# Three places for one-hot rows, MLP terms dealt evenly over the product batches, and layer 3 behind the next first picks in a DLRM tower

### What does this kernel compute?

```python
e = jnp.stack([tbl_0[ids[:, 0]], ..., tbl_25[ids[:, 25]]], axis=1)     # (2048, 26, 128)
c = jnp.concatenate([e, r_dense_x[:, None, :]], axis=1)               # 27 features of 128
interact = jnp.einsum('bfd,bgd->bfg', c, c)
z = interact[:, triu_i, triu_j]                                       # 351 pairs, k=1
h = jnp.concatenate([z, r_dense_x], axis=1)                           # (2048, 479)
h = jnp.maximum(h @ W_top1 + b_top1, 0.0)                             # 512
h = jnp.maximum(h @ W_top2 + b_top2, 0.0)                             # 256
y = h @ W_top3                                                        # (2048, 1), float32
```

### What does the change do?

The one-hot rows get three equal places of 8 chunks, taken in turn. VectorE makes three tables of the next block ahead instead of two, with the relu remainders of layer 1 between them. On TensorE the first pick of the next block is moved to the end of the block, in front of layer 3 of the block before, and the 24 terms of layers 1 and 2 go three at a time in front of each of the eight product batches, in place of whole layer-1 units in front of the first four batches and layer-2 units in front of the fifth and sixth. SyncE loads the ids of three late tables, not two, ahead of the exchange through DRAM. To make room, `z` lies where `h1_hi` lies, `h2` and the terms of layer 3 where `h1_lo` lies, and `zc` under the staging of the first loads; the waits follow from that.

```diff
@@ -17,6 +17,7 @@
 FIRST = [sum(CHUNKS[:j]) for j in range(NT + 1)]
 KCH = FIRST[NT]
 WIDE = 4
+SLOTS = 3
 GATHERED = [f for f in range(26) if f not in RESIDENT]
 NG = len(GATHERED)
...
@@ -73,18 +74,21 @@
         idb = sb("idb", [P, IDB, C], i32)
         tab_hi = sb("tab_hi", [P, KCH, D], f32r)
         tab_lo = sb("tab_lo", [P, KCH, D], f32r)
-        onehot = sb("onehot", [P, 18, C], f32r)
+        onehot = sb("onehot", [P, SLOTS * 8, C], f32r)
         rows = sb("rows", [P, TL, NG, D])
         dense_x = sb("dense_x", [P, C])
         et = sb("et", [P, TL, P // 2, F, 2])
+
+        shared = nc.sbuf_base
         zc = sb("zc", [P, F, TL * G])
-
-        shared = nc.sbuf_base
-        z = sb("z", [P, ZC, C])
         z_hi, z_lo = (sb(n, [P, ZC, C], f32r) for n in ("z_hi", "z_lo"))
+        h1_place = nc.sbuf_base
         h1_hi, h1_lo = (sb(n, [P, H1 // P, C], f32r) for n in ("h1_hi", "h1_lo"))
-        h2 = sb("h2", [P, H2 // P, C])
-        terms_hi, terms_lo = (sb(n, [P, C], f32r) for n in ("terms_hi", "terms_lo"))
+        z = nc.alloc_sbuf_tensor_at("z", [P, ZC, C], fp32, offset=h1_place)
+        late_place = h1_place + H1 // P * C * 4
+        h2 = nc.alloc_sbuf_tensor_at("h2", [P, H2 // P, C], fp32, offset=late_place)
+        terms_hi, terms_lo = (nc.alloc_sbuf_tensor_at(n, [P, C], f32r, offset=late_place + (H2 // P + k) * C * 4)
+                              for k, n in enumerate(("terms_hi", "terms_lo")))
         stage = nc.alloc_sbuf_tensor_at("stage", [P, STAGES, UNIT], fp32, offset=shared)
         dense_hi, dense_lo = (sb(n, [P, C], f32r) for n in ("dense_hi", "dense_lo"))
...
@@ -118,14 +122,21 @@
 
         def unit_slots(i):
             j, c, n = TABLE_UNITS[i]
-            first = 16 if c else 8 * (j % 2)
+            first = 8 * ((j + (1 if c else 0)) % SLOTS)
             return onehot[0:ROWS, first:first + n, :]
 
         def unit_used_before(b, i):
 
-            if i >= 2 and i < NT:
-                return b * NU + i - 1
-            return (b - 1) * NU + (i if i >= NT else NT - 2 + i) + 1
+            j, c, n = TABLE_UNITS[i]
+            earlier = [k for k in range(i) if unit_slots_first(k) == unit_slots_first(i)]
+            if earlier:
+                return b * NU + earlier[-1] + 1
+            last = [k for k in range(NU) if unit_slots_first(k) == unit_slots_first(i)][-1]
+            return (b - 1) * NU + last + 1
+
+        def unit_slots_first(i):
+            j, c, n = TABLE_UNITS[i]
+            return (j + (1 if c else 0)) % SLOTS
 
         def feature(t, slot, n=1):
...
@@ -256,7 +267,7 @@
                     sp.wait_ge(bias_row_ready, 2)
                 else:
 
-                    sp.wait_ge(z_lo_ready[ZC - 1], b)
+                    sp.wait_ge(l2_full, b * L2_UNITS)
 
                 for t in range(TL) if last_block(b) else [TL - 1]:
...
@@ -296,12 +307,12 @@
 
             def block_transfers(b):
                 early_idb(b + 1)
-                late_idb(b + 1, (IDB, IDB + 1))
+                late_idb(b + 1, range(IDB, IDB + SLOTS))
                 next_dense(b + 1)
                 exchange(b)
                 if not early(b, 1):
                     store_y(b - 1)
-                late_idb(b + 1, range(IDB + 2, NT))
+                late_idb(b + 1, range(IDB + SLOTS, NT))
 
             block_transfers(0)
...
@@ -425,24 +436,32 @@
                 if i == ZC:
                     last.then_inc(l1_full, 1)
 
-            def layer2(b, units):
-
-                terms = [(o, i) for o in units for i in range(H1 // P)]
-                if last_block(b):
-
-                    pe.wait_ge(products_copied, NB * TL * GU)
-                    terms.sort(key=lambda term: term[1])
-                elif units[0] == 0 and not early(b, 1):
-
-                    pe.wait_ge(y_ready, b)
-                for o, i in terms:
-                    if o == 0:
-                        pe.wait_ge(h1_lo_ready, b * L1_UNITS + i + 1)
-                    cols = slice(o * P, (o + 1) * P)
-                    last = times(l2_out(b, o), w2_hi[:, i, cols], w2_lo[:, i, cols],
-                                 h1_hi[:, i, :], h1_lo[:, i, :], i == 0, i == H1 // P - 1)
-                    if i == H1 // P - 1:
-                        last.then_inc(l2_full, 1)
+            def layer2(b, o, i):
+
+                if (o, i) == (0, 0):
+                    if last_block(b):
+
+                        pe.wait_ge(products_copied, NB * TL * GU)
+                    elif not early(b, 1):
+
+                        pe.wait_ge(y_ready, b)
+                if o == 0:
+                    pe.wait_ge(h1_lo_ready, b * L1_UNITS + i + 1)
+                cols = slice(o * P, (o + 1) * P)
+                last = times(l2_out(b, o), w2_hi[:, i, cols], w2_lo[:, i, cols],
+                             h1_hi[:, i, :], h1_lo[:, i, :], i == 0, i == H1 // P - 1)
+                if i == H1 // P - 1:
+                    last.then_inc(l2_full, 1)
+
+            L1_TERMS, L2_TERMS = L1_UNITS * (ZC + 1), L2_UNITS * (H1 // P)
+
+            def mlp_terms(b, first, n):
+
+                for k in range(first, first + n):
+                    if k < L1_TERMS:
+                        layer1(b, k // (ZC + 1), k % (ZC + 1))
+                    else:
+                        layer2(b, (k - L1_TERMS) // (H1 // P), (k - L1_TERMS) % (H1 // P))
 
             def layer3(b):
...
@@ -465,38 +484,26 @@
 
             def one_block(b):
                 behind = not early(b, 1)
-
-                def layer1_unit(o):
-                    for i in range(ZC + 1) if behind else ():
-                        layer1(b - 1, o, i)
-
-                for j in range(STEPS):
+                share = (L1_TERMS + L2_TERMS) // (2 * TL * GU)
+
+                for j in range(1, STEPS):
                     if j in TURNS:
                         transpose_rows(b, *TURNS[j])
                     pick_rows(b, j)
                 if behind:
                     wait_for_layer1(b - 1)
-                layer1_unit(0)
-                products(b, 0, 0, 0)
-                layer1_unit(1)
-                transpose_rows(b, 1, 2)
-                products(b, 0, 0, 1)
-                layer1_unit(2)
-                transpose_rows(b, 1, 3)
-                products(b, 0, 1, 0)
-                layer1_unit(3)
-                products(b, 0, 1, 1)
-                if behind:
-                    layer2(b - 1, [0])
-                products(b, 1, 0, 0)
-                if behind:
-                    layer2(b - 1, [1])
-                products(b, 1, 0, 1)
-                products(b, 1, 1, 0)
-                products(b, 1, 1, 1)
+                for n in range(2 * TL * GU):
+                    if n in (2, 3):
+                        transpose_rows(b, 1, n)
+                    if behind:
+                        mlp_terms(b - 1, share * n, share)
+                    products(b, n // (2 * GU), n // 2 % GU, n % 2)
+                if not last_block(b):
+                    pick_rows(b + 1, 0)
                 if behind:
                     layer3(b - 1)
 
+            pick_rows(0, 0)
             one_block(0)
             pe.wait_ge(weights_loaded, 2 * 16)
...
@@ -507,7 +514,9 @@
             for i in range(ZC + 1):
                 for o in range(H1 // P):
                     layer1(NB - 1, o, i)
-            layer2(NB - 1, [0, 1])
+            for i in range(H1 // P):
+                for o in range(L2_UNITS):
+                    layer2(NB - 1, o, i)
             layer3(NB - 1)
 
...
@@ -545,9 +554,12 @@
                 last.then_inc(hi_ready, 1)
 
             def copy_products(b, t, u):
-                if (t, u) == (0, 0) and not early(b, 1):
-
-                    act.wait_ge(scratch_written, b * Q * 16)
+                if (t, u) == (0, 0):
+
+                    if early(b, 1):
+                        act.wait_ge(lo_ready, NU + W_UNITS)
+                    else:
+                        act.wait_ge(scratch_written, b * Q * 16)
                 act.wait_ge(products_ready, g_use(b, t, u) + 1)
                 nc.scalar.copy(products_out(t, u), products_in(t, u)).then_inc(products_copied, 1)
...
@@ -577,7 +589,7 @@
             def relu2(b):
                 for o in range(L2_UNITS):
 
-                    act.wait_ge(l2_full, b * L2_UNITS + (o + 1 if last_block(b) else L2_UNITS))
+                    act.wait_ge(l2_full, (b + 1) * L2_UNITS)
                     nc.scalar.activation(h2[:, o, :], l2_out(b, o), ACT.Relu, bias=b2s[:, o:o + 1]).then_inc(h2_ready, 1)
 
...
@@ -609,19 +621,19 @@
                 behind = not early(b, 1)
                 if behind:
                     relu1(b - 1, 0)
-                    relu1(b - 1, 1)
                 copy_transposed(b, 1, 2)
                 copy_products(b, 0, 0)
+                copy_transposed(b, 1, 3)
                 if behind:
+                    relu1(b - 1, 1)
                     relu1(b - 1, 2)
-                copy_transposed(b, 1, 3)
+                copy_products(b, 0, 1)
```

(19 more changed lines are left out.)

### What did one profiled run look like?

The page is one execution under the profiler, slowest core; times in us unless marked ns, Lnnn a source line. Parts: engine busy times, 40 slices in busy tenths (PEclk is TensorE's granted clock), DMA queues, the critical chain, the costliest instruction groups (busy, mean ns, idle before and its releaser), DMA issues.

```text
span 411.2 us, 14372 instructions
## 1 busy us (share of the span) xinstructions
PE 346.9 (84%) x6258; PEld 321.7 (78%) x6258; DVE 238.1 (58%) x207; ACT 131.9 (32%) x286; POOL 249.8 (61%) x264
## 2 busy tenths in 40 slices
PE   0966667999897995999898995999988999999727
PEld 0855657989797984999797994898878888989626
DVE  4789572993197711994267911697168923971121
ACT  2443351433232331343233232243324232334202
POOL 6778777777777777777767772477757773000000
PEclk9989896999998998999989899899999999999968
DMA  6996745653256425543246423445245533310330
GB/s 182 269 261 198 142 100 133 134 138 87 68 154 137 97 68 128 118 114 93 67 123 132 116 73 92 101 111 107 68 108 110 135 77 89 87 17 5 47 64 0
DMA packets 53948, 44.71 MB, mean 109 GB/s; under 512 B 33236, under 2 KB 48081, under 8 KB 53907
## 3 DMA queue, kind: packets, MB, share of 16 engines
q1 hardware_dynamic: 45714, 27.29, 28.9%
q0 software_dynamic: 8192, 16.79, 16.4%
HBM read 38.08 MB, written 5.98 MB: 107 GB/s over the span
## 4 chain that ended last, share of the span: by engine, by line
PE 53%; DMA 15%; issue 11%; DVE 10%; SPq 8%; ACT 2%; POOL 1%; DVEq 0%
PE gram L393 13%; PE ring_m L361 10%; PE ring_m L362 8%; DVE onehot L664 8%; DMA scratch<-zc 7%; DMA idb<-in_col_ids 5%; PE ring_m L400 5%; SPq L267 4%; PE ring_m L401 4%; PE ring_m L402 3%; PE ring_t L373 3%; SPq L274 3%; PE mlp L400 2%; DMA rows<-in_tbl,ids_all 2%; PE mlp L401 2%
## 5 line engine op out<-in xcount | busy, mean ns | idle before, releaser
L321 POOL DMA_INDIRECT rows<-in_tbl,ids_all x256 | 248.9, 972 | 93.5 <-issue 75.9
L664 DVE TENSOR_TENSOR onehot<-idb,numbers 125x2048 fp32r<-125x2048 int32 (+1 forms) x88 | 185.0, 2138 | 53.2 <-PE ring_m L362 41.2
L361 PE MATMUL ring_m<-onehot,tab_hi 125*128 125x256 f32 x656 | 179.2, 308 | 39.6 <-DVE onehot L664 17.9
L361 PEld LDWEIGHTS ring_m<-onehot,tab_hi 125*128 125x128 f32 x656 | 133.7, 204 | 49.6 <-issue 31.4
L362 PE MATMUL ring_m<-onehot,tab_lo 125*128 125x256 f32 x656 | 171.4, 295 | 0.0
L362 PEld LDWEIGHTS ring_m<-onehot,tab_lo 125*128 125x128 f32 x656 | 134.4, 205 | 0.0
L393 PE MATMUL gram<-et 128*27 128x27 f32 x4096 | 56.8, 196 | 12.5 <-issue 11.4
L527 ACT COPY et<-ring_t 128x512 f32<-128x512 f32 x64 | 42.1, 657 | 77.5 <-PE ring_t L373 74.7
L393 PEld LDWEIGHTS gram<-et 128*27 128x27 f32 x4096 | 46.9, 108 | 24.3 <-issue 17.1
L521 ACT COPY et<-ring_m 128x256 f32<-128x256 f32 x80 | 27.7, 406 | 81.0 <-PE ring_m L362 81.0
L691 DVE SCALAR_TENSOR_TENSOR h_lo<-ring_m,h_hi 128x256 fp32r<-128x256 f32 x30 | 12.6, 424 | 55.5 <-ACT h_hi L575 45.1
(11 more groups left out here) (70 smaller groups left out, 239.4 us busy)
## 6 DMA issues: line engine op xcount, KB each, us to landing
idb<-in_col_ids SPq DMA_DIRECT2D x80, 128.0 KB, 3.8
scratch<-zc SPq DMA_DIRECT2D x28, 182.2 KB
stage<-in_tbl SPq DMA_DIRECT2D x10, 448.0 KB
rows<-in_tbl,ids_all POOLq DMA_INDIRECT x256
z<-scratch SPq DMA_DIRECT2D x16, 117.0 KB
dense_x<-in_r_dense_x SPq DMA_DIRECT2D x8, 128.0 KB
z<-scratch SPq DMA_DIRECT2D x8, 104.0 KB
stage<-in_W_top SPq DMA_DIRECT2D x3, 256.0 KB
```

The lines of the kernel that those rows point to most:

```text
L321: pool.indirect_dma_start(out=rows[:, t, k, :], out_offset=None, in_=tables[f], in_offset=bass.IndirectOffsetOnAxis(ap=ids_all[:, b, t, k: ...
L361: nc.tensor.matmul(out, tab_hi[0:ROWS, FIRST[j] + k, :], chosen[:, k - c, :], start=(k == 0), stop=False)
L664: nc.vector.tensor_tensor(unit_slots(i).rearrange("p n (s r) -> p n s r", r=WIDE), ids, row, ALU.is_equal).then_inc(onehot_ready, 1)
```

### How long did it take before?

| what | value |
|---|---|
| median of 3 runs | 409.18 us |
| profiled execution | 413.03 us, its span 411.2 us |
| TensorE matmul busy | 346.9 us (84%), 6258 instructions |
| VectorE busy | 238.1 us (58%), of it one-hot rows 185.0 us in 88 instructions |
| ScalarE busy | 131.9 us (32%) |
| GpSimd busy | 249.8 us (61%) |
| granted TensorE clock, mean | 0.95 |
| chain that ended last, by engine | PE 53%, DMA 15%, issue 11%, DVE 10%, SPq 8% |

### Did it help?

Change in run time: -6.9%.

The changed kernel takes 381.07 us (379.47 to 382.56) against 409.82 us (406.37 to 411.55) on the same chip: a ratio of 0.931, 95% interval 0.923 to 0.938. The profiled span fell from 411.2 to 380.7 us, by 30.5 us.

The account below looks back on a forecast made before the run. TensorE was taken to bound every block; 2.8 us a block gained, less 0.2 us, gave net 2.6 us in six loop blocks, 16 us, less perhaps 1 us in the prologue: 15 us, so 394 us, range 384 to 405.

Parts of the forecast that it names:

- The jump itself stays: At the loop's jump TensorE idles up to 4.6 us with no releaser; the forecast left this in place.
- The clock: TensorE's clock averages 0.93 over 24 us of picks after the jump, losing 1.7 us; half, 0.8 us, was to return.
- Three places: VectorE works one table further ahead; one-hot waits and layer 3's short one vanish, about 2 us a block together.
- The ids of table 7 go out before the exchange: VectorE stands up to 2.8 us for these ids, queued behind the exchange, costing TensorE up to 2.5 us; loading them earlier helps.
- The first pick ahead of layer 3 frees VectorE: Pick 0 in front of layer 3 frees a place before the jump, so VectorE compares while TensorE jumps; no separate size.
- Even dealing brings nothing by itself: Dealing MLP terms evenly moves matmuls but removes none; thinner cover of the last picked copy may cost 0.2 us.
- The prologue's 1 us: Before the loop, product copies now wait for the weights' staging, costing perhaps 1 us.

### Why the prediction had the direction right and the size wrong

The forecast was 394 us, 384 to 405; the kernel takes 381.1 us. The gain has two causes of like size. One was in the forecast, the third place for one-hot rows. The other was not, and that it came is luck: the change moved TensorE's loop within the program, and its passes were then no longer fetched anew. Either alone is worth 3 to 4%, both together 6 to 7%. Measured apart, as ratios to the kernel before, with the length of the five loop blocks of one profile, which leaves the added matmuls out:

| kernel | ratio | five blocks, us | instruction packets | long gaps at jumps, us |
|---|---|---|---|---|
| before | 1 | 235.1 | 36 | 4.61, 3.94 |
| loop shifted by 16 added matmuls, nothing else | 0.968 | 224.4 | 18 | none |
| first pick of the next block ahead of layer 3, nothing else | 0.979 | 226.3 | 18 | none |
| three places, ids and shared buffers only | 0.959 | 225.8 | 36 | 4.71, 4.18 |
| these three places, loop shifted by 16 added matmuls | 0.944 | 212.2 | 19 | none |
| the whole change, but two places | 0.972 (medians) | 223.2 | 18 | none |
| the whole change, but the old dealing of MLP terms | 0.934 | 213.3 | 18 | none |
| the whole change | 0.931 | 208.6 | 18 | none |
| the whole change, loop moved by 111 added matmuls | 1.002 (an estimated 0.951 without the 21.3 us they take) | 222.1 | 37 | 3.51, 3.75 |

- **"The jump itself stays": wrong, and the main miss.** I took TensorE's idle time at the loop's jump as a fixed price of a jump. Over five blocks the waits without a releaser fell from 12.5 to 0.8 us, 2.3 of the 5.3 us that a block gained, where 2.6 were forecast. 8.6 of the 12.5 us are two refetches: each gap of 3.5 to 5.5 us comes with nine packets on the instruction queue, 18 without a gap, 27 with one, 36 with two, 45 with three, and one more in two kernels to which matmuls had been added. Shifting the loop took them away without touching what it does, and shifting the changed kernel's loop brought two back. In one profile each, the five kernels with the loop at the old place, or moved on from the new one by 111 matmuls, had one to three such gaps, and the six with the loop 16 matmuls behind the old place had none. The other 3.6 us were waits within runs of products; such waits came with and without a refetch.

  The Trainium skill (Runtime: NRT & Kernel Launch, section Instruction fetch mechanics) gives TensorE an instruction memory of 128 KiB, refilled in blocks of 16 KiB or 256 instructions. By that page a pass of some 782 matmuls with as many weight loads (6258 of each over eight blocks) is an estimated 100 KB, a little over six blocks. The trace agrees with the size of a block: 0.59 MB in 36 packets are 16 KB each, and 18 packets are about the estimate for three such passes (block 0, the loop once, block 7). The Trainium skill's same section also says that a taken branch to a target outside a window of two pages has to wait for a fetch. There the measurement decides: in the changed kernel the loop jumped back five times over more than two pages by this estimate, and the run has no packet beyond those 18. That the place at which the loop begins decides how many blocks it touches, and so whether it is kept, fits all eleven profiles but is not shown as the reason. Nine packets are more than a pass by this estimate, and why only every second jump refetched in the kernel before, and one of five after a unit of layer 2 had been moved within the loop, stays open.

- **The clock: right in kind, too small.** I expected 0.8 us a block, half of the clock loss. All of it came: the five blocks had 0.93 to 1.00 before and 1.00 after, which is some 1.1 us a block by the one block before that ran at 1.00. TensorE's busy time fell by as much again at the same clock (11.2 us in all), a term that the forecast did not have. In the kernel before, 4.6 us of idle time at a jump were followed by a granted clock of 0.63 over 4 us, with pick matmuls of 0.41 us against 0.28 at the full clock. In the changed kernel no wait of TensorE over these blocks is longer than 1.0 us, and the clock stays at 1.00.

- **Three places: right, and worth more than the waits that were there to see.** The forecast had the waits for one-hot rows and layer 3's short one vanish, about 2 us a block; the five blocks before had only 7.8 us of them, and 2.2 went, 0.4 us a block (one-hot 7.2 to 5.6, layer 3 0.6 to none). Their worth shows most when the gaps are gone: with two places (the kernel before, its loop shifted) TensorE then waits 12.2 us, and after a wait of 2.26 us its clock was 0.58 over 4 us; with three (loop shifted too) it waits 6.3 us, none of them longer than 1.4 us, and the clock is 1.00 in every one of the five blocks. The gaps at the jump had been giving VectorE time to catch up. Where the gaps stayed, three places alone still gave 0.959: the five blocks had 2.8 us less of one-hot waits and 5.2 us less busy time of TensorE than in the kernel before. With two places in the changed kernel the time is 402.2 us, against 413.6 of the kernel before on that chip. The third place was not taken apart from the shared buffers and the earlier ids that come with it; the buffers alone are not it, since the kernel with two places has them.

- **"The ids of table 7 go out before the exchange" takes the stall away: wrong as to how.** VectorE's wait for ids moved to table 8 and grew, from 11.1 to 17.6 us over the whole run. What changed is what it costs, now that VectorE is a table further ahead: over five blocks it waited 12.6 us for ids, up to 3.0 us at a time, and TensorE at most 1.0 us for one-hot rows; with two places it waited 13.2 us, and TensorE up to 3.1 us.

- **The first pick ahead of layer 3 frees VectorE: not borne out.** Without it, but with the loop where it had put it, the kernel is as fast: five blocks of 212.2 us against 213.3 with it, both with three places and the old dealing. Alone in the kernel before it gave 0.979, less than the bare shift did; that difference is not explained. It does hide layer 3's wait once the even dealing ends layer 2 only one product batch ahead of layer 3, where the kernel before had three: without it layer 3 waited 12.0 us in seven blocks.

- **Even dealing brings nothing by itself: right, as far as these runs can tell.** 0.934 with the old one, 0.931 with the new, intervals overlapping. **The prologue's 1 us: not seen**; VectorE ended its work ahead of the first layer 3 1.6 us earlier than before.

### What carries over to other kernels?

An unexplained wait at a loop's jump, with a step in the packets of the instruction queue, is worth a test that moves the loop by a few instructions before any reordering is credited: here that alone was worth some 3%. When a change moves instructions ahead of a hardware loop, its gain or loss may be that of the shift; run the old work at the new place, or the new work at the old one. And an engine that hides behind another's gaps has to be costed as if they were gone.

### What did the hardware show that I had not expected?

A loop pass of about 782 matmuls either ran with no packet on the instruction queue beyond those of its first time, or was fetched anew with nine packets at a price of 3.5 to 5.5 us at the jump, and the choice went by some 32 instructions of shift. Products of 27 columns in runs of 128 to 192 also met short waits without a releaser, 0.3 to 2.3 us behind some 110 to 176 of them, in several kernels, and not in all passes. And 111 matmuls of only 32 columns took 21.3 us, 192 ns apiece; over 21 us of them the trace has TensorE busy throughout and its granted clock at 0.56.
